# Mixing the energies ahead of the bias products on TensorE

### Which function is being tuned?

```python
def _L0_conv_ref(x, w_c, Wq, bq, Wk, bk, Wv, bv, ln_g, ln_b):
    q = jnp.einsum('bcqd,ed->bcqe', x, Wq) + bq
    k = jnp.einsum('bcqd,ed->bcqe', x, Wk) + bk
    v = jnp.einsum('bcqd,ed->bcqe', x, Wv) + bv
    energy = jnp.einsum('bcqd,bckd->bcqk', q, k)
    energy1 = jnp.einsum('al,bclv->bcav', w_c, energy)          # the mixing
    mu = jnp.mean(energy1, axis=-1, keepdims=True)
    var = jnp.mean(jnp.square(energy1 - mu), axis=-1, keepdims=True)
    energy1 = (energy1 - mu) * jax.lax.rsqrt(var + 1e-5) * ln_g + ln_b
    att = jax.nn.softmax(energy1 / 64 ** 0.5, axis=-1)
    return jnp.einsum('bcal,bclv->bcav', att, v)

x = x + _L0_conv_ref(_gn(x), ...)      # x: (1024, 64, 14, 64) float32
```

### What was edited?

In even steps TensorE issues the mixing before the bias products. Since all of them write the same PSUM tile that VectorE reads, the waits move with them: the mixing first waits until VectorE has read the group means (`gvar_ready`), the row sums wait for mixing and bias products, and the biases no longer wait for the mixing of an earlier unit.

```diff
@@ def biases(q)
                 dve.wait_ge(bias_mm, groups(q))
-                if unit(q // UNIT - 2):
-                    dve.wait_ge(mix_mm, q // UNIT - 1)
                 dve.wait_ge(gscale_ready, groups(q))
@@ def row_sums(u)
                 dve.wait_ge(mix_mm, u + 1)
+                if has(UNIT * (u + 2)):
+                    dve.wait_ge(bias_mm, u + 3)
                 nc.vector.reduce_sum(esum[:], mixed, AX_X).then_inc(esum_ready, 1)
@@ def mixing(u)
                 pe.wait_ge(en_ready, UNIT * (u + 1))
                 after(pe, cent_ready, u)
+                if has(UNIT * (u + 2)):
+                    pe.wait_ge(gvar_ready, u + 3)
                 for s in range(PAIR):
@@ the steps of TensorE
                 if q % UNIT == 1 and has(q + 3):
                     group_means(q + 3)
+                if q % UNIT == 0 and unit(u):
+                    mixing(u)
                 if q % UNIT == 0 and has(q + 2):
                     bias_products(q + 2)
-                if q % UNIT == 0 and unit(u):
-                    mixing(u)
                 if has(q):
                     energies(q)
```

### What did one profiled run look like?

How to read it: one execution, slowest core, us unless ns; L and a number is a source line. 1 busy time by engine, 2 the same in 40 slices (tenths; PEclk the granted TensorE clock), 3 DMA queues, 4 the chain that set the end, 5 groups by cost and what they waited for, 6 DMA issues and landing times.

```text
span 499.0 us, 18714 instructions; the slowest of 8 cores (490.9 to 499.0 us)
## 1 busy us (share of the span) xinstructions
PE 452.3 (91%) x7560; PEld 313.4 (63%) x7560; DVE 309.9 (62%) x648; ACT 341.6 (68%) x609; POOL 285.1 (57%) x428
## 2 busy tenths in 40 slices
PE   1699789999999999999999999999999999998875
PEld 1275557776667677666677666676776666765452
DVE  7423545776766766766677676776677666555432
ACT  1356727877787888777787778777877777883211
POOL 6414645666666666666666666666666666555600
PEclk9959959999999999999999999999999999999889
DMA  8970014577888887787887788888887765566673
GB/s 227 325 275 3 12 34 125 155 250 269 270 271 264 253 277 235 242 257 237 255 247 245 261 274 272 268 262 267 241 266 262 235 216 161 170 176 214 189 258 156
DMA packets 40164, 110.73 MB, mean 222 GB/s; under 512 B 7184, under 2 KB 7184, under 8 KB 40080
## 3 DMA queue, kind: packets, MB, share of 16 engines
q1 hardware_dynamic: 39936, 109.08, 69.5%
q10 hardware_dynamic: 144, 0.47, 0.3%
HBM read 63.39 MB, written 29.36 MB: 186 GB/s over the span
## 4 chain that ended last, share of the span: by engine, by line
POOL 39%; PE 26%; issue 21%; DVE 7%; SPq 1%; ACT 1%; POOLq 1%; DMA 0%; DVEq 0%
PE ps_m L660 11%; POOL att L326 10%; POOL cg L318 6%; POOL gscale L303 6%; POOL t L344 5%; PE ps_h L676 4%; DVE cent L520 3%; PE ps_e L694 3%; PE ps_m L652 3%; PE ps_z L633 2%; POOL rden_s L322 2%; POOL t L348 2%; PE ps_m L653 2%; PE ps_o L682 2%; POOL nw L337 1%
## 5 line engine op out<-in xcount | busy, mean ns | idle before, releaser
L386 ACT ACTIVATE hbd<-ps_h,h_bias,gscale 64x896 f32<-64x896 f32 x128 | 140.0, 1094 | 63.2 <-PE ps_h L676 61.5
L694 PEld LDWEIGHTS ps_e<-xt,hbd 128*60 128x60 f32 x4096 | 122.1, 139 | 22.8 <-ACT hbd L386 16.3
L694 PE MATMUL ps_e<-xt,hbd 128*60 128x28 f32 x4096 | 129.1, 220 | 0.0
L676 PE MATMUL ps_h<-xt,a_wts 64*64 64x448 f32 x512 | 117.2, 577 | 4.2 <-ACT a_wts L403 2.7
L682 PE MATMUL ps_o<-zt,v_wts 64*64 64x448 f32 x512 | 112.2, 555 | 6.8 <-DVE res L553 6.8
L633 PE MATMUL ps_z<-att_bd,xs 128*64 128x112 f32 x2048 | 112.8, 263 | 3.0 <-DMA att_bd<-att_t 2.8
L553 DVE SCALAR_TENSOR_TENSOR res<-ps_o,o_bias,xt 128x896 f32<-128x896 f32 x64 | 73.4, 1147 | 54.5 <-PE ps_o L682 51.4
L633 PEld LDWEIGHTS ps_z<-att_bd,xs 128*64 128x64 f32 x2048 | 100.4, 139 | 8.8 <-issue 4.4
L318 POOL TENSOR_TENSOR cg<-cent,g_all 128x448 f32<-128x448 f32 x32 | 36.6, 1144 | 95.1 <-DVE cent L520 95.1
L395 ACT ACTIVATE zt<-ps_z 128x896 f32<-128x896 f32 x64 | 58.7, 917 | 32.8 <-PE ps_z L633 32.8
L472 DVE BATCH_NORM_STATS2 stats<-xt 128x6 f32<-128x448 f32 x128 | 77.8, 616 | 1.2 <-DMA xt<-in_x_t 1.2
(11 more groups left out here) (59 smaller groups left out, 502.7 us busy)
## 6 DMA issues: line engine op xcount, KB each, us to landing
xs<-in_x_rows SPq DMA_DIRECT2D x64, 512.0 KB, 5.9
xt<-in_x_t SPq DMA_DIRECT2D x64, 448.0 KB, 7.2
out_t<-res SPq DMA_DIRECT2D x64, 448.0 KB, 5.2
att_bd<-att_t SPq DMA_DIRECT2D x256, 64.0 KB, 2.8
const<-in_consts ACTq DMA_DIRECT2D x1, 463.0 KB, 6.8
```

The costliest lines, as they stand in the source:

```text
L386: nc.scalar.activation(hbd[batch(b), q % 2, :, b, 0:ROWS].rearrange("p (y h) w -> p y h w", y=SIDES), ps_h[batch(b), :, 0:HALF].rearrange( ...
L676: h = nc.tensor.matmul(ps_h[batch(b), j, 0:HALF], a_wts[batch(b), q % W_SLOTS], columns(q, HALF * j, HALF)[batch(b)], start=True, stop=True)
L694: e = nc.tensor.matmul(ps_e[FOUR * c:FOUR * c + TALL, m * ROWS:(m + 1) * ROWS], hbd[:, q % 2, 2 * g + j].rearrange("p b w -> p (b w)")[:, ...
```

### How long did it take before?

| what | value |
|---|---|
| time, median of 3 runs | 503.44 us (502.37 to 505.19) |
| the profiled execution's own time | 500.82 us |
| its span on the slowest core (core 6) | 499.0 us |
| spans of all cores | 490.9 to 499.0 us |
| granted TensorE clock, core 6 / core 0 / core 7 | 0.964 / 0.991 / 0.988 |
| busy: TensorE, ScalarE, VectorE, GpSimd | 91%, 68%, 62%, 57% |
| TensorE's waits for `gshift`, 40 to 470 us, core 0 | 17.1 us in 28 waits |
| the same, core 7 | 16.7 us in 28 waits |

### Did it help?

The edit saved 3.0% of the run time.

| | before | with the change |
|---|---|---|
| time, median | 502.9 us (500.88 to 505.19, 4 runs) | 488.54 us (484.3 to 489.27, 4 runs) |
| ratio, 95% interval | | 0.9696 (0.9626 to 0.9766) |
| the profiled execution's own time | 500.82 us | 484.3 us |
| its span, slowest core | 499.0 us (core 6) | 482.5 us (core 3) |
| its span, fastest core | 490.9 us | 470.1 us |

The kernel became 14.4 us faster; by the interval of the ratio, 12 to 19 us. The profiled executions show all cores: the mean of their eight spans fell from 494.7 to 475.3 us, by 19.4 us.

The account below looks back on a forecast made before the run. TensorE's order of work and a loop through GpSimd were taken to bound the kernel together. 30 units x (0.47 - 0.05) = 12.6 us, taken as 11.5 us after losses, gave 492 us, range 486 to 500.

Parts of the forecast that it names:

- a loop through GpSimd: Waits from gshift through bias products, mixing, row sums, centring and GpSimd's softmax to the next gshift; 13.45 us per two-step unit.
- The length of the loop: Chain from gshift to next gshift: without the mixing's 1.62 us it falls to about 11.8 us, so TensorE alone sets the pace.
- TensorE's own work: TensorE's unit without the 0.47 us wait: 12.98 us; 0.05 us given back for the weight load between mixing and energies.
- What went back: Part of the 12.6 us lost to clock dips on slowest core 6, VectorE's waits and attention's transfers; 11.5 us kept.
- The way to the other side: Granted clock falls 3% more on the slowest core, costing some 15 us, ending about 506 us; slower overall had chance 0.04.

### Why was the prediction right, and which size was off?

**The cause.** The forecast was that TensorE and a loop through GpSimd bound the kernel together, and that the change takes the mixing out of the loop. That is what the runs show. With the old order kept and the bias products reading the shift of the group before, which is there in time (so the biases are those of another group, the work the same), the kernel took 484.0 us against 505.7 us (ratio 0.959); with the new order kept and the wait for the shift put ahead of the mixing again, it took 502.2 us (0.996). An extra 0.67 us operation on GpSimd cost 0.61 us a unit before the change, and after it the unit stayed at 12.80 us. The main cause of the 3.0% is that the mixing no longer waits for `gshift`: TensorE's pause of 0.47 us in each unit of 13.45 us goes away.

**The length of the loop.** It was put at 11.8 us, below TensorE's own work, by taking the mixing's 1.62 us off. The rest of the loop, from the row sums to the next `gshift`, is indeed as long as it was: 10.94 us before (257.40 to 268.34) and 10.93 us with the change (248.44 to 259.37). The slack by the forecast would have been about 1.2 us; the trace of the changed kernel has 1.06 us between `gshift` and the bias products, and with 0.67 us added to GpSimd 0.45 us is left of it. This step held. The forecast called this rest centring and the softmax on GpSimd; it isn't GpSimd's work alone. In the kernel before GpSimd stood still twice in it, for VectorE:

```profile
258.76 1.14 POOL L318 TENSOR_TENSOR cg<-cent,g_all 128x448 f32<-128x448 f32 x1 [2.76 <-DVE cent L520]
...
261.33 0.30 POOL L322 TENSOR_TENSOR rden_s<-rden,const 128x64 f32<-128x64 f32 x1 [1.43 <-DVE rden L540]
```

**TensorE's own work: the term that was mis-sized.** The forecast took 0.47 us off each unit for the wait and gave 0.05 us back, because the small products now stand between mixing and energies. Nothing was given back. Before, the two small groups took 0.38 and 0.22 us and the mixing 1.62 us, 2.22 us in all; with the change it is 1.70, 0.12 and 0.22 us, 2.04 us. The first weight load of the bias products falls under the mixing (at 247.46 us, with the matmuls from 247.83 us on; before, both were recorded at 255.14 us, right behind `gshift`). So the term was +0.18 us and not -0.05 us, and a unit fell by 0.65 us, from 13.45 to 12.80 us, where 0.42 us was forecast. Of the 0.18 us, 0.08 us belong to the missing wait as well: with the old order and the early shift the three took 2.14 us. The other 0.10 us is the order's own. So 0.55 us of the 0.65 us come from the wait and 0.10 us from the order.

The Trainium skill, page "TensorE: Matmul & The Clock Gate", section "Step-by-step: what each phase is for", says that TensorE's queue can pull a weight load ahead of matmuls in flight, while the matmuls stay in program order. The trace agrees where nothing holds the load back: the bias products' first load at 247.46 us lies 0.37 us before their first matmul, inside the mixing.

**What went back.** The forecast kept 1.1 us for the granted clock of the slowest core and for other waits. 30 units by 0.65 us make 19.5 us, and averaged over the eight cores that is what came: the mean span fell by 19.4 us in the profiled executions (494.7 to 475.3 us). The slowest core's fell only by 16.5 us there, and the median of the times by 14.4 us. By the interval, 12 to 19 us, this loss of up to some 5 us is barely clear of noise. With the change the cores lie 12.4 us apart (470.1 to 482.5 us), before it 8.1 us.

What parts the cores lies before the steady part. Here are the same bias products, of the same two units, on core 2 and then on core 3 of the changed kernel:

```profile
57.44 0.38 PE L652 MATMUL ps_m<-gshift,a_bd 128*128 128x2 f32 x2 [1.61 <-POOL gshift L306]
...
83.13 0.28 PE L652 MATMUL ps_m<-gshift,a_bd 128*128 128x2 f32 x2
```

```profile
63.92 0.38 PE L652 MATMUL ps_m<-gshift,a_bd 128*128 128x2 f32 x2 [1.62 <-POOL gshift L306]
...
94.29 0.28 PE L652 MATMUL ps_m<-gshift,a_bd 128*128 128x2 f32 x2
```

Core 3 is 6.5 us behind at the first and 11.2 us at the second. The first loss is a slow stretch that both kernels have. Between 30 and 40 us cores 0, 1, 3 and 6 of the kernel before did 84 or 85 matmuls and the other four 157, and just the four cores with 84 or 85 are those with the long spans (497.1 to 499.0 us against 490.9 to 491.9 us). With the change core 3 did 84 matmuls there and core 2 159. The second loss, 4.7 us, lies between 60 and 80 us (stretch, us, TensorE busy, matmuls, granted clock, DMA share, GB/s), core 2 first:

```profile
60.00:70.00 10.00, 10.00 (x128) 0.87 0.16 39
70.00:80.00 10.00, 10.00 (x222) 1.00 0.51 169
```

```profile
60.00:70.00 10.00, 8.38 (x84) 0.74 0.22 55
70.00:80.00 10.00, 10.00 (x113) 0.58 0.28 59
```

In these 20 us core 3 did 197 matmuls and core 2 350, at mean clocks of 0.66 and 0.94. Such dips are there before the change too (0.69 and 0.80 on core 6, the slowest then, in the same 20 us). So the gap in the slowest core's gain comes with slow stretches outside the steady part, whose length differs from core to core; that the change makes them longer is not shown. The attention's transfers cost a little as well: between 40 and 460 us TensorE waited for them 1.6 us in all on core 3 and 4.4 us on core 2; no run isolated that. With the old order and the early shift no core waited for `gshift` between 40 and 460 us, and there the second slow stretch is gone: from 50 to 80 us the granted clock was 1.00 on all eight cores, where it was 0.77 to 1.00 with the change (0.77 on core 3). So the wait for `gshift` that the change leaves ahead of the steady part has a share in what went back.

**The way to the other side.** It was that the granted clock falls by 3% once TensorE has no pause. The medians of the two dies were 0.989 and 0.989 before, 0.984 and 0.984 after; the slowest core had 0.964 before and 0.978 after. In the steady part (140 to 380 us) the granted clock was 1.00 on all cores in both kernels, and the matmuls of the energies took 217 ns each on all of them in both. It did not come.

**The time.** 492 us was forecast, 486 to 500 us as the range; 488.54 us was measured. The mechanism was right. That the number is so close is in part luck, as two wrong sizes partly cancel: the gain per unit was larger by 0.23 us, some 7 us over 30 units, and about 5 us were lost on the slowest core where 1.1 us was forecast. With the right gain per unit and the forecast's own loss the sum would have been about 485 us (503.44 - 19.5 + 1.1), just below the range.

### What carries over to other kernels?

Where the chain of waits comes back to its own start every iteration, its length over one turn is the period, whatever the busy shares say; here the work of an engine that was busy for 57% of the span stood in the loop that set the pace of one at 91%. Long work that doesn't need a late value should be issued ahead of the short work that does, because on an engine that keeps its order it is otherwise tied to that value too. To test such a loop, lengthen it by a known amount: if the period grows by that amount it bounds, and if nothing happens it has slack.

The Trainium skill, page "Perfetto Trace Analysis", section "Optimization Strategy", says that consistent bubbles can mean that SBUF or PSUM ran out. The trace has such a bubble, 0.47 us in every unit, but with another cause: all buffers stayed as they were and the early shift alone removed it.

### What did the runs show of the hardware?

In the changed kernel TensorE of core 3 paused for 1.62 us for `gshift` from 62.3 us on, and worked slowly after it. The timeline of core 3, first in that stretch and then in the steady part:

```profile
64.45 3.14 PE L696 MATMUL ps_e<-xt,hbd 128*60 128x28 f32 x64
```

```profile
248.26 1.95 PE L696 MATMUL ps_e<-xt,hbd 128*60 128x28 f32 x64
```

64 such matmuls took 3.14 us there and 1.95 us here. The mean granted clock from 60 to 70 and from 70 to 80 us, 0.74 and 0.58, lies between its two levels (0.5 is 1.2 GHz and 1.0 is 2.4 GHz); from 66 to 77 us it was 0.50. Core 2 had the same pause, 1.61 us ahead of 57.44 us, and its clock fell too, but from 60 to 63 us it was 0.56 and from 62 to 66 us 0.92. In the steady part of the kernel before, where the pauses were 0.5 us, it stayed at 1.00.

All eight cores of the changed kernel had this pause of 1.6 us. On six the granted clock from 50 to 80 us was 0.77 to 0.94, and one h product took 623 to 651 ns there in the mean; on cores 1 and 6 it was 1.00, with 549 ns. With the old order and the early shift, which took the pause away, it was 1.00 on all eight, with 548 to 550 ns. Core 3 of that kernel (stretch, us, TensorE busy, matmuls, granted clock, DMA share, GB/s):

```profile
50.00:80.00 30.00, 28.43 (x470) 1.00 0.14 35
```

So this fall came only with the pause, but not with every such pause. That is one profiled execution of each kernel; what decides whether the clock falls, and for how long, stays open.

The clock's record is not always the clock. These are the h products between 30 and 40 us, core 2 first and then core 3 (matmuls, busy us, mean ns), and last those of core 3 between 67 and 71 us. The granted clock is recorded as 1.00 for the first two and as 0.50 for the last:

```profile
L678 PE MATMUL ps_h<-xt,a_wts 64*64 64x448 f32 x16 | 3.4, 549 | 0.3 <-ACT a_wts L403 0.3
```

```profile
L678 PE MATMUL ps_h<-xt,a_wts 64*64 64x448 f32 x16 | 6.5, 965 | 0.0
```

```profile
L678 PE MATMUL ps_h<-xt,a_wts 64*64 64x448 f32 x8 | 3.3, 965 | 0.0
```

One takes 549 ns on core 2 and 965 ns on core 3, and 965 ns is what it takes on core 3 where the record says 0.50. So core 3 ran at the lower level between 30 and 40 us too, while the record said 1.00. In the kernel before it was the same: cores 0, 1 and 3 took 965 ns for one in these 10 us at a recorded 1.00, and core 6 took 959 ns at a recorded 0.51. The durations are the better witness. The Trainium skill, page "TensorE: Matmul & The Clock Gate", section "Seeing it yourself", warns that the clock's events in a trace can be unreliable; the trace agrees, with 965 ns at a recorded 1.00.
